# Attention in one layer of a two-layer kernel: a third pair of PSUM banks for score tiles, and outputs copied out of PSUM by ScalarE

## The edit

The score tiles get three pairs of banks (2 and 3, 4 and 5, 6 and 7) in turn. Outputs of every head go to bank 6, sums to bank 7 (bank 0 for the last head but one), so they share the third pair. ScalarE copies a head's outputs from bank 6 to `o_raw` when its values are complete; the reciprocal is written in place over the sums, and scaling and splitting work on `o_raw`. The waits follow: the sums no longer wait for row maxima but for the sixth exponential of the running head, the values for the sixth too, a step from the fourth on for the exponential three steps back, and the third step for the copy and scaling of earlier heads.

```diff
--- before.py
+++ after.py
@@ -40,7 +40,8 @@
 DQK = 64
 EPS = 1e-5
 S_BANK, T_BANK, O_BANK = 0, 4, 6
-ST_BANK = 2
+SUM_BANK = 7
+ST_BANK, ST_SLOTS = 2, 3
 SLOTS = 3
 STAGES = 4
 QK_ITEMS = 2 * PAIRS * HALVES
@@ -58,7 +59,13 @@
 
 def sum_bank(h):
 
-    return O_BANK if h == HEADS - 1 else 0
+
+    return 0 if h == HEADS - 2 else SUM_BANK
+
+
+def st_bank(t):
+
+    return ST_BANK + 2 * (t % ST_SLOTS)
 
 
 def layer0(nc, ctx, x, w_qkv, w_proj, gn_scale, gn_bias, b_qk, b_v, b_proj, x1_dram):
@@ -94,7 +101,7 @@
     acc = sb("acc", [P, 2, N])
     xb = sb("xb", [P, KC, N])
     o_stage = sb("o_stage", [P, 2, BANK], F32R)
-    r_bc = sb("r_bc", [P, BANK])
+    o_raw = sb("o_raw", [P, BANK])
     ones = sb("ones", [P, HD])
     half_max = sb("half_max", [P, QT, 2])
     shift = sb("shift", [P, 32], F32R)
@@ -140,6 +147,7 @@
     sum_ready = sem("sum_ready")
     inv_done = sem("inv_done")
     pv_ready = sem("pv_ready")
+    o_copied = sem("o_copied")
     o_scaled = sem("o_scaled")
     o_hi_done = sem("o_hi_done")
     o_done = sem("o_done")
@@ -319,7 +327,7 @@
                     act.wait_ge(pv_ready, b * HEADS + h)
                 act.wait_ge(acc_done, b * HEADS * ADDS + (h - 1) * ADDS + max(t, 1))
             act.wait_ge(st_ready, b * HEADS * KT + h * KT + t + 1)
-            bank = ST_BANK + 2 * (t % 2)
+            bank = st_bank(t)
             nc.scalar.activation(pt[:, t, :], ps[:, bank:bank + 2, :].rearrange("p a n -> p (a n)"), ACT.Exp
                                  ).then_inc(exp_done, 1)
 
@@ -333,7 +341,14 @@
             if h >= 1:
                 act.wait_ge(o_moved, b * HEADS * 32 + h * 32)
             act.wait_ge(o_scaled, b * HEADS + h + 1)
-            nc.scalar.activation(o_stage[:, 0, :], ps[:, O_BANK + h % 2, :], ACT.Copy).then_inc(o_hi_done, 1)
+            nc.scalar.activation(o_stage[:, 0, :], o_raw[:], ACT.Copy).then_inc(o_hi_done, 1)
+
+        def output_copy(b, h):
+
+            if h >= 1:
+                act.wait_ge(o_done, b * HEADS + h)
+            act.wait_ge(pv_ready, b * HEADS + h + 1)
+            nc.scalar.activation(o_raw[:], ps[:, O_BANK, :], ACT.Copy).then_inc(o_copied, 1)
 
         def split_hi(b, k):
             act.wait_ge(gn_done, b * KC + k + 1)
@@ -360,6 +375,7 @@
                     spread_shift(b, h + 1)
                 if h >= 1:
                     output_hi(b, h - 1)
+                output_copy(b, h)
             output_hi(b, HEADS - 1)
             if last:
                 prepare(act)
@@ -490,14 +506,15 @@
 
         def output(b, h, between=None):
             dve.wait_ge(sum_ready, b * HEADS + h + 1)
-            nc.vector.reciprocal(r_bc[:], ps[:, sum_bank(h), :]).then_inc(inv_done, 1)
+            r = ps[:, sum_bank(h), :]
+            nc.vector.reciprocal(r, r).then_inc(inv_done, 1)
+            dve.wait_ge(o_copied, b * HEADS + h + 1)
             dve.wait_ge(inv_done, b * HEADS + h + 1)
-            o = ps[:, O_BANK + h % 2, :]
-            nc.vector.tensor_tensor(o, o, r_bc[:], ALU.mult).then_inc(o_scaled, 1)
+            nc.vector.tensor_tensor(o_raw[:], o_raw[:], r, ALU.mult).then_inc(o_scaled, 1)
             if between is not None:
                 norm_stats(b + 1, *between)
             dve.wait_ge(o_hi_done, b * HEADS + h + 1)
-            nc.vector.tensor_tensor(o_stage[:, 1, :], o, o_stage[:, 0, :].bitcast(F32), ALU.subtract).then_inc(o_done, 1)
+            nc.vector.tensor_tensor(o_stage[:, 1, :], o_raw[:], o_stage[:, 0, :].bitcast(F32), ALU.subtract).then_inc(o_done, 1)
 
         def qk_lo(b, i):
             tile = i // 2
@@ -616,8 +633,6 @@
             s, t, half = h % SLOTS, step // 2, step % 2
             if step == 0 and c == 0:
                 pe.wait_ge(qk_loaded[s], b * ((HEADS + 2 - s) // SLOTS * 64) + (h // SLOTS + 1) * 64)
-                if h >= 3:
-                    pe.wait_ge(inv_done, b * HEADS + h - 2)
             if not (h == 0 and step == 0):
                 pe.wait_ge(max_done, b * HEADS * 2 * QT + (h * QT + step) * 2 + c - 1)
             rows = slice(c * HD, (c + 1) * HD)
@@ -630,7 +645,7 @@
             rows, cols = slice(c * HD, (c + 1) * HD), slice(t * P, (t + 1) * P)
             keys, queries = ((k_hi[rows, s, cols], q_hi[rows, s, :]), (k_hi[rows, s, cols], q_lo[rows, e, :]),
                              (k_lo[rows, e, cols], q_hi[rows, s, :]), (one_row[rows, :], q_sh[rows, e, :]))[n]
-            return nc.tensor.matmul(ps[:, ST_BANK + 2 * (t % 2) + c, :], keys, queries, start=(n == 0), stop=(n == 3))
+            return nc.tensor.matmul(ps[:, st_bank(t) + c, :], keys, queries, start=(n == 0), stop=(n == 3))
 
         def step(b, h, t, more):
 
@@ -639,10 +654,14 @@
             if t == 0:
                 pe.wait_ge(lo_loaded[h % 2], b * 4 * 64 + (h // 2 + 1) * 64)
                 pe.wait_ge(shift_in[h % 2], b * 4 * 64 + (h // 2 + 1) * 64)
-            if h == 0 and t < 2:
+            if t >= ST_SLOTS:
+                pe.wait_ge(exp_done, b * HEADS * KT + h * KT + t - ST_SLOTS + 1)
+            elif h == 0 and t < 2:
                 pe.wait_ge(qk_lo_done, b * QK_ITEMS + (14, 16)[t])
-            else:
-                pe.wait_ge(exp_done, b * HEADS * KT + h * KT + t - 1)
+            elif h >= 1 and t == 2:
+                pe.wait_ge(o_copied, b * HEADS + h)
+                if h >= 2:
+                    pe.wait_ge(o_scaled, b * HEADS + h - 1)
             scores_turned(b, h, t, 1, 0)
             scores_turned(b, h, t, 0, 0)
             scores_turned(b, h, t, 1, 1)
@@ -659,19 +678,19 @@
 
         def sums_across(b, h):
             pe.wait_ge(acc_done, b * HEADS * ADDS + (h + 1) * ADDS)
+            if h < HEADS - 2:
+                pe.wait_ge(exp_done, b * HEADS * KT + (h + 1) * KT + 6)
             for c in range(2):
                 last = nc.tensor.matmul(ps[c * HD:(c + 1) * HD, sum_bank(h), :], ones[:],
                                         acc[:, h % 2, c * BANK:(c + 1) * BANK], start=True, stop=True)
             last.then_inc(sum_ready, 1)
 
         def values(b, h):
-            e = h % 2
-            if h >= 2:
-                pe.wait_ge(o_done, b * HEADS + h - 1)
             for k in range(KT):
-                pe.wait_ge(exp_done, b * HEADS * KT + h * KT + k + 1)
+
+                pe.wait_ge(exp_done, b * HEADS * KT + h * KT + max(k + 1, 6))
                 for c in range(2):
-                    last = nc.tensor.matmul(ps[c * HD:(c + 1) * HD, O_BANK + e, :], v_sb[:, k, h * HD:(h + 1) * HD],
+                    last = nc.tensor.matmul(ps[c * HD:(c + 1) * HD, O_BANK, :], v_sb[:, k, h * HD:(h + 1) * HD],
                                             pt[:, k, c * BANK:(c + 1) * BANK], start=(k == 0), stop=(k == KT - 1))
             last.then_inc(pv_ready, 1)
 
@@ -719,18 +738,14 @@
                 for t in range(KT):
                     step(b, h, t, h < HEADS - 1)
                     if h == HEADS - 1 and t == KT // 2:
-                        pe.wait_ge(inv_done, b * HEADS + h - 1)
                         sums_across(b, h - 1)
                 if 1 <= h < HEADS - 1:
-
-                    pe.wait_ge(max_done, b * HEADS * 2 * QT + (h + 2) * 2 * QT - 1)
                     sums_across(b, h - 1)
                 values(b, h)
 
-            pe.wait_ge(inv_done, b * HEADS + HEADS - 1)
+            pe.wait_ge(o_scaled, b * HEADS + HEADS - 1)
             pe.wait_ge(o_moved, b * HEADS * 32 + 2 * 32)
             project(b, 0, range(0, 6))
-            pe.wait_ge(o_done, b * HEADS + HEADS - 1)
             sums_across(b, HEADS - 1)
             for k in (1, 2):
                 pe.wait_ge(o_moved, b * HEADS * 32 + (k + 1) * 2 * 32)
```

## What the kernel has to compute

```python
h = group_norm(x, gn_scale, gn_bias)
hf = h.reshape(B, C, N)
qkv = jnp.einsum('oc,bcn->bon', qkv_w, hf) + qkv_b[None, :, None]
q, k, v = jnp.split(qkv, 3, axis=1)
q = q.reshape(B, num_heads, head_dim, N)
...
attn = jnp.einsum('bhcn,bhcm->bhnm', q * scale, k)
attn = jax.nn.softmax(attn, axis=-1)
out = jnp.einsum('bhnm,bhcm->bhcn', attn, v)
out = out.reshape(B, C, N)
out = jnp.einsum('oc,bcn->bon', proj_w, out) + proj_b[None, :, None]
return x + out.reshape(B, C, H, W)
```

## Baseline

| what | value |
|---|---|
| time, median of 3 runs | 2667.38 us (2664.7 to 2669.26) |
| profiled execution | 2666.0 us, span 2664.2 us |
| PE (TensorE matmul) busy | 2604.4 us, 98% |
| DVE (VectorE) busy | 1785.3 us, 67% |
| ACT (ScalarE) busy | 941.6 us, 35% |
| POOL (GpSimd) busy | 1071.5 us, 40% |
| granted TensorE clock, mean | 0.998 |

### Its profile

How to read it: one execution, slowest core, us unless ns; L and a number is a source line. 1 busy time by engine, 2 the same in 40 slices (tenths; PEclk the granted TensorE clock), 3 DMA queues, 4 the chain that set the end, 5 groups by cost and what they waited for, 6 DMA issues and landing times.

```text
span 2664.2 us, 39014 instructions
## 1 busy us (share of the span) xinstructions
PE 2604.4 (98%) x13824; PEld 1819.8 (68%) x13824; DVE 1785.3 (67%) x2531; ACT 941.6 (35%) x1158; POOL 1071.5 (40%) x453
## 2 busy tenths in 40 slices
PE   6999999999999999999999999999989999999998
PEld 5665765765586567557665765765578888888887
DVE  5688479658847874885688479658665565556555
ACT  2343144235314432451343144234332343234322
POOL 0496079329806940991496079229800000000000
PEclk9999999999999999999999999999999999999999
DMA  3662554265345525443662554264343222322232
GB/s 131 186 151 76 170 138 112 88 200 137 87 146 164 127 93 182 118 96 113 185 151 78 172 139 107 87 205 100 88 143 107 67 78 67 106 75 79 72 93 79
DMA packets 149210, 319.19 MB, mean 120 GB/s; under 512 B 22992, under 2 KB 23632, under 8 KB 149072
## 3 DMA queue, kind: packets, MB, share of 16 engines
q1 hardware_dynamic: 146512, 317.09, 41.8%
q10 hardware_dynamic: 2560, 0.26, 0.1%
HBM read 176.50 MB, written 100.66 MB: 104 GB/s over the span
## 4 chain that ended last, share of the span: by engine, by line
PE 88%; issue 5%; DMA 3%; ACT 1%; DVE 1%; POOL 1%; SPq 1%; POOLq 0%; DVEq 0%
PE ps L633 15%; PE ps L674 15%; PE ps L605 13%; PE ps L1123 13%; PE ps L695 7%; PE ps L624 7%; PE ps L683 6%; PE ps L1074 4%; PE ps L1083 2%; PE ps L663 2%; PE ps L1095 2%; PE ps L1065 2%; DMA l_k_ll<-l_k_ll 1%; ACT pt L323 1%; POOL acc L294 1%
## 5 line engine op out<-in xcount | busy, mean ns | idle before, releaser
L294 POOL TENSOR_TENSOR acc<-acc,pt 128x1024 f32<-128x1024 f32 x384 | 913.3, 2378 | 30.1
L481 DVE TENSOR_REDUCE half_max<-ps 128x1 f32<-128x512 f32 x1024 | 657.1, 687 | 148.9 <-PE ps L624 148.5
L323 ACT ACTIVATE pt<-ps 128x1024 f32<-128x1024 f32 x512 | 523.6, 1027 | 360.8 <-PE ps L633 359.6
L294 POOL TENSOR_TENSOR acc<-pt 128x1024 f32<-128x1024 f32 x64 | 153.5, 2398 | 808.3 <-ACT pt L323 808.3
L624 PE MATMUL ps<-k_hi_rows,q_hi_rows 64*128 64x512 f32 x1024 | 445.2, 466 | 7.2 <-DVE half_max L481 6.5
L674 PE MATMUL ps<-pt,v_sb 128*64 128x512 f32 x2048 | 451.1, 593 | 0.0
L674 PEld LDWEIGHTS ps<-pt,v_sb 128*64 128x64 f32 x2048 | 145.7, 137 | 289.0 <-issue 267.9
L605 PE MATMUL ps<-ho,wqkv_hi 128*128 128x512 f32 x1024 | 323.2, 397 | 0.0
L633 PE MATMUL ps<-q_hi_rows,k_hi_rows 64*128 64x512 f32 x1024 | 311.5, 438 | 5.1 <-ACT pt L323 5.1
L624 PEld LDWEIGHTS ps<-k_hi_rows,q_hi_rows 64*128 64x128 f32 x1024 | 175.8, 183 | 169.3 <-DVE half_max L481 62.9
L633 PE MATMUL ps<-q_lo_rows,k_hi_rows 64*128 64x512 f32 x1024 | 268.0, 392 | 0.0
(11 more groups left out here) (108 smaller groups left out, 3727.6 us busy)
## 6 DMA issues: line engine op xcount, KB each, us to landing
k_hi_rows<-k_hi_scratch SPq DMA_DIRECT2D x128, 256.0 KB, 4.8
k_lo_rows<-k_lo_scratch SPq DMA_DIRECT2D x128, 256.0 KB, 4.4
ho<-o_stage SPq DMA_DIRECT2D x128, 256.0 KB, 3.7
x_sb<-x_scratch SPq DMA_DIRECT2D x36, 512.0 KB, 5.0
x_res<-x_scratch SPq DMA_DIRECT2D x66, 256.0 KB, 3.0
xb<-x SPq DMA_DIRECT2D x32, 512.0 KB, 5.7
q_hi_scratch<-pt SPq DMA_DIRECT2D x64, 256.0 KB, 2.6
q_lo_scratch<-pt SPq DMA_DIRECT2D x64, 256.0 KB, 3.2
```

Source lines behind the costliest of these rows:

```text
L294: nc.gpsimd.tensor_tensor(sums, pt[:, 0, :] if j == 1 else sums, pt[:, j, :], ALU.add).then_inc(acc_done, 1)
L323: nc.scalar.activation(pt[:, t, :], ps[:, bank:bank + 2, :].rearrange("p a n -> p (a n)"), ACT.Exp).then_inc(exp_done, 1)
L481: nc.vector.tensor_reduce(half_max[:, c * QT // 2 + t, half:half + 1], ps[:, c, :], AX_X, ALU.max, negate=True).then_inc(max_done, 1)
```

## On the chip

Run time went up by 0.8%.

The changed kernel takes 2687.41 us (median of 4 runs, 2685.48 to 2690.4) against 2667.43 us before: a ratio of 1.008, 95% interval 1.0065 to 1.0095. It is slower by 20 us, 0.8%, and the interval leaves out 1.

What follows compares the result with a forecast made beforehand. The prediction took TensorE's fixed order, paced by VectorE's row maxima, to bound the attention part; 10 us from the sums and 7 us from the last head gave 2667.4 - 17 = 2650 us, predicted 2651 us, range 2643 to 2662.

Steps and rivals of the forecast that it cites:

- of about the old size with other operands: VectorE's reciprocal, scaling and subtraction after the change: claimed to keep about their old time, counted as nothing.
- The copy by ScalarE: One added copy of a head's outputs as each values part ends: ScalarE was said to have room, counted as nothing.
- the slack: VectorE's idle time of 1.17 us a head in front of the row maxima, which longer VectorE operations would use up first.
- the other side: VectorE 1.6 us longer a head from the reciprocal in PSUM and operations behind it: 0.4 us lost 48 times, 2669 us; slower 0.07.
- The first term of the gain: Column sums no longer wait for the next-to-last row maximum, starting at 404.43 instead of 404.64: 48 x 0.21 = 10 us.
- The second term: Last head's steps no longer wait for the exponential two steps back: 8 x 1.1 = 9 us, counted as 7 us.

## Looking back

### Why the prediction was wrong

The forecast was a gain of 17 us, to 2651 us (2643 to 2662); the kernel took 2687.41 us, 20 us more than before. Two steps failed: a cost of 26 to 29 us that was counted as nothing, and a gain of 10 us that wasn't there.

**The main cause: the subtraction waits for GpSimd.** The prediction counted VectorE's operations as "of about the old size with other operands". That step failed. The change moves the outputs from PSUM to `o_raw` in SBUF, so the subtraction that forms the low part reads two SBUF operands. It went from 692 to 2368 ns, 107 us over 64 heads, while the reciprocal and the scaling, with at most one SBUF operand, kept their time. Three runs settle it. With the whole change and only the scaled outputs kept in PSUM the subtraction took 692 ns and the kernel 2658.4 us; with that operand alone moved to SBUF in the kernel before, the subtraction took 2371 ns and the kernel 2691.62 us against 2665.59 us; with the whole change and GpSimd's additions cut to one column from the second on (most of the sums left out) it took 692 ns again, and the kernel 2649.9 us. So for the subtraction it takes both: two SBUF operands, and an addition of GpSimd in progress. In the trace of the changed kernel the subtraction that begins at 413.70, 0.21 us into an addition, ends at 416.39, 0.55 us after that addition; the last one of an image, with GpSimd done, takes 0.69 us. The copy by ScalarE, which the prediction counted as nothing too, did cost nothing that shows: with it and the short subtraction a middle head took 18.34 us, against 18.32 us before.

The Trainium skill says this in "SBUF — State Buffer", section "Who interferes with whom": a VectorE instruction with two SBUF inputs contends with a GpSimd instruction that reads SBUF, and whoever starts first keeps the shared port for its whole instruction while the other is blocked. The trace agrees: 53 subtractions began during an addition, took 2.62 to 2.89 us and all ended 0.55 us after its end, while three that began just ahead of an addition took 0.69 us, and that addition took 2.89 us where the mean was 2.38 us before.

The profile before had the sign of it. A product of 128x32 elements, `sq<-sq`, took 2012 ns on average, with both operands in SBUF and GpSimd adding; it takes 192 ns when GpSimd is nearly idle. A tiny operation with the duration of another engine's instruction is a wait in disguise: it is booked as busy time, and the waits in the profile don't list it. Two SBUF operands aren't the condition for every kind of operation, though: `gs<-gs`, an operation of 128x2 elements on one SBUF operand and constants, took 1958 ns in the same profile and 169 ns with GpSimd nearly idle.

**What the slack absorbed, and how the other side was sized.** The prediction named a way to be slower: 1.6 us more on VectorE in a head, from the reciprocal written into PSUM and the operations behind it, less 1.17 us of idle time in front of the row maxima; 0.4 us lost 48 times, which with 17 us of gain against it gives 2669 us. The reciprocal kept its time (3357 and 3365 ns). The subtraction, in a middle head, grew by 2.69 - 0.69 = 2.00 us, all of the idle time went, and the head grew from 18.32 to 19.17 us, 0.85 us, twice the loss named. It wasn't lost 48 times: between the traces with the long and the short subtraction 28 heads (four in each image but the last) lose 0.8 us, the others at most 0.3 us, and the last sums of each image come 0.5 us later behind the sums ahead of them, about 30 us in all. In the times it is 2687.4 - 2658.4 = 29 us out of 107 us of longer operations; the rest fell into idle time. That the slack goes first held; the loss in a head was guessed too low, and the gain set against it was too high.

**The first term of the gain was nothing.** The prediction took 10 us (48 x 0.21) from freeing the column sums of their wait for the row maxima. With that wait gone and the subtraction short, the sums start 403.60 - 403.13 = 0.47 us after the start of the last pair of score matmuls; before, it was 404.64 - 404.20 = 0.44 us. A middle head took 18.34 us against 18.32 us. The waits before had named the row maxima as what ended the idle time of the weight load (17.5 us, 48 times, 0.36 us each); that was the signal that came last, not what held the load. Without it the same load in the changed kernel shows the same idle time with "issue" behind it, which stands for no wait that the profile shows (20.3 us, 56 times, again 0.36 us each). What does hold it wasn't isolated. At that place TensorE goes from weights of 64 rows to weights of 128 rows. The Trainium skill, "TensorEngine Tiling (Array Packing)", section "Key Properties", says that a change of the tiling mode drains the engine; the gap fits that, but no run here varied it alone.

**The second term had the mechanism right.** In the last head of an image, which has no row maxima, steps waited for the exponential two steps back; by the prediction's reading this was 0.37 us three times. The forecast was 8 x 1.1 = 9 us, counted as 7 us because GpSimd's last addition ends only 1.15 us before the last sums start. But 8 x 1.15 = 9.2 us is no tighter than 9 us, so no sum gives the 7 us. With three pairs of banks and the subtraction short, the reciprocals on both sides of that head's steps stand as follows, before:

```profile
460.72 3.36 DVE L493 RECIPROCAL r_bc<-ps 128x512 f32<-128x512 f32 x1 [0.34 <-PE ps L663]
...
474.37 3.36 DVE L493 RECIPROCAL r_bc<-ps 128x512 f32<-128x512 f32 x1 [4.01 <-PE ps L663]
```

and with the change and the scaled outputs in PSUM, with its last sums behind them:

```profile
459.72 3.37 DVE L510 RECIPROCAL ps<-ps 128x512 f32<-128x512 f32 x1 [0.34 <-PE ps L684]
...
472.35 3.37 DVE L510 RECIPROCAL ps<-ps 128x512 f32<-128x512 f32 x1 [3.03 <-PE ps L684]
...
486.92 1.08 PE L684 MATMUL ps<-acc,ones 128*64 128x512 f32 x4 [0.31 <-POOL acc L302]
```

13.65 us become 12.63 us, 1.0 us an image or 8 us in all, and the last sums then wait 0.31 us for GpSimd, as the prediction said they would. In time that kernel was 2665.59 - 2658.4 = 7.2 us faster than before, with an interval of 5 to 11 us; its middle heads kept their length, so this term accounts for it. That the time meets the 7 us so closely is luck.

So the account closes with runs that don't use the changed kernel's own time: 7.2 us gained, none of it from the sums, and 26.0 us lost in the kernel before when only the operand was moved, give 2667.4 - 7.2 + 26.0 = 2686.2 us, against 2687.4 us measured.

### What to carry to other kernels

When a change moves an operand from PSUM to SBUF, count for every VectorE operation behind it how many of its operands lie in SBUF, and look whether GpSimd works at that time: here the second one made 0.69 us into 2.37 us on average, and keeping one operand in PSUM took it back. Look in the profile for tiny operations with the duration of another engine's instruction; they show such contention as busy time where no wait is listed, and for some kinds of operation one SBUF operand is enough. And what the profile names as the end of a wait is the last signal to come, so before a wait is priced as a gain, look whether the same gap stands where that wait is absent.

### What the runs showed of the hardware

The contention costs both sides: GpSimd's 384 additions went from a mean of 2378 to 2424 ns with the subtraction of two SBUF operands, in the changed kernel and in the kernel before with that operand alone moved. What the subtraction loses is what is left of the addition when it begins. Begun 0.01 to 0.29 us into an addition of 2.36 us, it took 2.62 to 2.89 us in the changed kernel; begun 1.24 to 1.27 us into one, seven times in the kernel before with the operand moved, it took 1.65 to 1.68 us; begun just ahead of one, or with GpSimd idle, 0.69 us.
